# Grouped 128-channel product with GELU on eight cores: all transfers in one queue, in one-way stretches

## The edit

There are 16 tiles of 4096 columns and none smaller, and 12 slots in SBUF in place of the ring of 11. SyncE issues every load and every store, in one queue and in this order: loads 0 to 11, stores 0 to 7, loads 12 to 15, stores 8 to 15. A store is issued after its tile's four GELUs, a load into a used slot after the store that empties it has landed. The chunks, the PSUM slots and the work of TensorE, VectorE and ScalarE for a chunk stay as they are.

```diff
-FULL = 4096
-RAMP = [FULL // 8, FULL // 8, FULL // 4, FULL // 2]
-WIDTHS = RAMP + [FULL] * (COLUMNS // FULL - 2) + RAMP[::-1]
-RING = 11 * FULL
+WIDE = 4096
+TILES = COLUMNS // WIDE
+SLOTS = 12
+EMPTIED = 8
+REFILLED = TILES - SLOTS
 BANK = 512
 CHUNK = 2 * BANK
+CHUNKS = WIDE // CHUNK
...
-        ring = ctx.enter_context(nc.sbuf_tensor("ring", [C, RING], fp32))
+        slots = ctx.enter_context(nc.sbuf_tensor("slots", [C, SLOTS, WIDE], fp32))
...
+        def cells(t, first, width):
+            return slots[:, t % SLOTS, first:first + width]
...
         @block.sync
         def _(sp):
-            for t in range(TILES):
-                for u in freed_by(t):
-                    sp.wait_ge(tile_stored[u], DMA)
-                sp.dma_start(in_ring(t), dram_tile(x, t)).then_inc(tile_loaded[t], DMA)
+            def load(t):
+                sp.dma_start(slots[:, t % SLOTS, :], x[t]).then_inc(tile_loaded[t], DMA)
+
+            def store(t):
+                sp.wait_ge(gelu_ready, (t + 1) * CHUNKS)
+                sp.dma_start(out[t], slots[:, t % SLOTS, :]).then_inc(tile_stored[t], DMA)
+
+            for t in range(SLOTS):
+                load(t)
+            for t in range(EMPTIED):
+                store(t)
+            for t in range(SLOTS, SLOTS + REFILLED):
+                sp.wait_ge(tile_stored[t - SLOTS], DMA)
+                load(t)
+            for t in range(EMPTIED, TILES):
+                store(t)
             for t in range(TILES):
                 sp.wait_ge(tile_stored[t], DMA)
...
         @block.scalar
         def _(act):
             act.dma_start(weights[:, :], wc).then_inc(weights_loaded, DMA)
             for t in range(TILES):
...
                     act.wait_ge(sum_ready, n + 1)
-                    nc.scalar.activation(in_ring(t, first, width), in_ring(t, first, width),
+                    nc.scalar.activation(cells(t, k * CHUNK, CHUNK), cells(t, k * CHUNK, CHUNK),
                                          GELU).then_inc(gelu_ready, 1)
-                act.wait_ge(gelu_ready, n + 1)
-                act.dma_start(dram_tile(out, t), in_ring(t)).then_inc(tile_stored[t], DMA)
```

More of the change, by code:

```diff
@@ L19 @@
 COLUMNS = IMAGES * PIXELS
-FULL = 4096
-RAMP = [FULL // 8, FULL // 8, FULL // 4, FULL // 2]
-WIDTHS = RAMP + [FULL] * (COLUMNS // FULL - 2) + RAMP[::-1]
-STARTS = [sum(WIDTHS[:t]) for t in range(len(WIDTHS))]
-TILES = len(WIDTHS)
-RING = 11 * FULL
+WIDE = 4096
[3 more added lines that the diff above has]
+REFILLED = TILES - SLOTS
 BANK = 512
 CHUNK = 2 * BANK
+CHUNKS = WIDE // CHUNK
 PSUM_SLOTS = 4
 DMA = 16
[L36 to L47, removed]
 def build_program():
@@ L77, in build_program @@
         gelu_ready = sem("gelu_ready")
-        def in_ring(t, first=0, width=None):
-            start = STARTS[t] % RING + first
-            return ring[:, start:start + (WIDTHS[t] if width is None else width)]
+        def cells(t, first, width):
+            return slots[:, t % SLOTS, first:first + width]
         block = ctx.enter_context(nc.Block())
@@ L114, in _ @@
             for t in range(TILES):
-                for n, first, width in chunks_of(t):
+                for k in range(CHUNKS):
+                    n = t * CHUNKS + k
                     dve.wait_ge(product_ready, n + 1)
-                    nc.vector.tensor_tensor(in_ring(t, first, width), products[:, n % PSUM_SLOTS, 0:width],
-                                            in_ring(t, first, width), ADD).then_inc(sum_ready, 1)
+                    nc.vector.tensor_tensor(cells(t, k * CHUNK, CHUNK), products[:, n % PSUM_SLOTS, :],
+                                            cells(t, k * CHUNK, CHUNK), ADD).then_inc(sum_ready, 1)
         @block.scalar
@@ L151 @@
     for core, result in enumerate(results):
-        tiles = [result["out"][C * s:C * (s + w)].reshape(C, w) for s, w in zip(STARTS, WIDTHS)]
-        columns = np.concatenate(tiles, axis=1).reshape(C, IMAGES, PIXELS)
+        columns = result["out"].reshape(TILES, C, WIDE).transpose(1, 0, 2).reshape(C, IMAGES, PIXELS)
         out[core // GROUPS, :, core % GROUPS] = columns.transpose(1, 0, 2)
```

20 lines of the change are left out of this document (9 added, 11 removed).

## What the kernel has to compute

```python
# x: (8, 512, 128, 128) float32, wc: (4, 128, 128) float32
xr = jnp.transpose(x, (0, 2, 3, 1)).reshape(B, H, W, 4, 128)
out = jnp.einsum('bhwij,ijk->bhwik', xr, wc)
out = out.reshape(B, H, W, C).transpose(0, 3, 1, 2)
return jax.nn.gelu(x + out, approximate=False)
```

## Baseline

| what | before |
|---|---|
| time, median of 3 runs | 212.19 us |
| span of the profiled execution, slowest core (no time of its own is given beside the span) | 212.7 us |
| spans of the 8 cores | 211.1 to 212.7 us |
| busy: TensorE / VectorE / ScalarE | 152.0 (71%) / 78.7 (37%) / 69.4 (33%) us |
| moved by DMA, mean rate over the span | 67.23 MB, 316 GB/s |
| chain that ended last | TensorE 67%, another core or an unknown queue 20%, DMA 8% |
| 2 MB load, 2 MB store: median from issue to landing | 81.7 us, 41.2 us |
| idle time of TensorE, most of it ended by | 56.2 us, a load (49.9 us) |

### One profiled run, no edit

One profiled execution on the slowest core, in us unless ns is written; L12 is line 12 of the kernel. 1 busy time (PEld: TensorE's weight loads), 2 busy tenths in 40 slices (PEclk: granted clock), 3 DMA queues, 4 the chain that ended last, 5 costly groups with the idle time before them and its releaser, 6 DMA issues.

```text
span 212.7 us, 1013 instructions; the slowest of 8 cores (211.1 to 212.7 us)
## 1 busy us (share of the span) xinstructions
PE 152.0 (71%) x256; PEld 60.0 (28%) x256; DVE 78.7 (37%) x66; ACT 69.4 (33%) x67; POOL 0.2 (0%) x4
## 2 busy tenths in 40 slices
PE   1963999999691897918929689591995919966321
PEld 0221444444240342403313133240432404412000
DVE  0242375656262043621523515262242622651011
ACT  0423155454333033330421504343043431450111
POOL 0000000000000000000000000000000000000000
PEclk9996698888888578865876868887578876886755
DMA  5999999999999999999999999999999999999993
GB/s 118 290 318 332 334 321 309 373 320 351 310 327 320 333 322 302 327 336 317 323 311 345 323 317 327 320 342 314 323 327 320 327 337 332 332 322 305 344 336 153
DMA packets 6484, 67.23 MB, mean 316 GB/s; under 512 B 720, under 2 KB 848, under 8 KB 2384
## 3 DMA queue, kind: packets, MB, share of 16 engines
q1 hardware_dynamic: 3168, 33.56, 55.2%
q10 hardware_dynamic: 3312, 33.62, 42.4%
HBM read 33.62 MB, written 33.55 MB: 316 GB/s over the span
## 4 chain that ended last, share of the span: by engine, by line
PE 67%; another core or an unknown queue 20%; DMA 8%; issue 2%; DVE 1%; SPq 1%; ACT 0%; DVEq 0%; ACTq 0%
PE products L105 67%; DMA ring<-x 8%; DVE ring L117 1%; SPq L91 1%; ACT ring L127 0%; DVEq L116 0%; ACTq L126 0%
## 5 line engine op out<-in xcount | busy, mean ns | idle before, releaser
L105 PE MATMUL products<-ring,weights 128*128 128x512 f32 x256 | 152.0, 760 | 56.2 <-DMA ring<-x 49.9
L117 DVE TENSOR_TENSOR ring<-products,ring 128x1024 f32<-128x1024 f32 (+1 forms) x66 | 78.7, 1192 | 130.3 <-PE products L105 130.3
L127 ACT ACTIVATE ring<-ring 128x1024 f32<-128x1024 f32 (+1 forms) x66 | 68.1, 1031 | 132.7 <-DVE ring L117 132.2
L105 PEld LDWEIGHTS products<-ring,weights 128*128 128x128 f32 x256 | 60.0, 241 | 146.6 <-issue 146.6
L127 ACT ACT_TABLE_LOAD x1 | 1.3, 1283 | 7.6 <-DVE ring L117 7.6
L51 POOL MEMSET const-bfloat16-1.0<- 128x1 bf16 x1 | 0.1, 102 | 0.0
L51 POOL MEMSET const-uint8-127<- 128x1 uint8 x1 | 0.1, 102 | 0.0
L51 POOL MEMSET const-float32-1.0<- 128x1 f32 x1 | 0.1, 99 | 0.0
L51 POOL MEMSET const-float32-0.0<- 128x1 f32 x1 | 0.1, 98 | 0.5 <-issue 0.5
## 6 DMA issues: line engine op xcount, KB each, us to landing
ring<-x SPq DMA_DIRECT2D x14, 2048.0 KB, 81.7
out<-ring ACTq DMA_DIRECT2D x14, 2048.0 KB, 41.2
ring<-x SPq DMA_DIRECT2D x2, 1024.0 KB, 46.3
out<-ring ACTq DMA_DIRECT2D x2, 1024.0 KB, 23.6
ring<-x SPq DMA_DIRECT2D x4, 256.0 KB, 51.1
ring<-x SPq DMA_DIRECT2D x2, 512.0 KB, 48.4
out<-ring ACTq DMA_DIRECT2D x4, 256.0 KB, 10.3
out<-ring ACTq DMA_DIRECT2D x2, 512.0 KB, 19.0
```

The lines of the kernel that those rows point to most:

```text
L105: last = nc.tensor.matmul(products[:, n % PSUM_SLOTS, bank:bank + BANK], weights[:, :], in_ring(t, first + bank, BANK), start=True, stop=True)
L117: nc.vector.tensor_tensor(in_ring(t, first, width), products[:, n % PSUM_SLOTS, 0:width], in_ring(t, first, width), ADD).then_inc(sum_read ...
L127: nc.scalar.activation(in_ring(t, first, width), in_ring(t, first, width), GELU).then_inc(gelu_ready, 1)
```

## Forecast, written ahead of the run

The prediction took transfers to bound the kernel: loads 103.3 us plus stores 98.7 us make 202 us, with 3 us before the first byte and 1.5 us after the last 206.5 us, range 199 to 213.5.

## On the chip

The kernel now needs 3.0% less time.

The kernel after takes 206.54 us, median of 4 runs (206.51 to 206.58), against 212.78 us for the kernel before beside it (4 runs, 211.87 to 213.92). The ratio is 0.9704, 95% interval 0.9664 to 0.9744: faster by 3.0%. In the profiled execution the spans of the eight cores are 202.6 to 205.3 us.

The account below looks back on a forecast made before the run.

Parts of the forecast that it names:

- Transfers bound the kernel, and the new order starves nothing: Whole kernel: DMA engines always busy from 96 to 136 us at 324 GB/s; in the new queue order nothing waits for compute.
- Rate: loads at 325 and stores at 340 GB/s: One-way stretches: 33.56 MB each of loads and stores take 103.3 + 98.7 = 202 us.
- The windows that were taken for one-way: Kernel before: 18 to 22 us, mostly loads, 319 GB/s; 200 to 204 us, mostly stores, 348 GB/s.
- 3 us before the first byte: Start of the kernel: 3 us added to the 202 us of transfers, as the first load starts at 2.91 us.
- Ends: Tail and head: last 9 us move what takes 6.1, head loses about 1 more; 2.5 us given back, 209.7 us.
- The way to slower: Loads alone keep 55.2%, 117.4 us; stores alone gain nothing, 103.6 us; with 4.5 us of ends 225.5 us; slower 0.12.
- 1.5 us behind it: End of the kernel: 1.5 us after the last byte, added to the 202 us of transfers.

## Afterwards

### Why the prediction of 206.5 us held, and where its parts were off

The main cause of the gain is the direction of the traffic. With loads and stores flowing at once the cores move 324 to 327 GB/s each; with all loads and stores in one-way stretches loads run at 337 and stores at 353 to 355, and over the 180 us of the middle the rate is 342 instead of 326, worth 8.8 us, of which the end gives 1.4 back. The runs separate it from what changed beside it. With full tiles, 12 slots and two queues in both, one-way stretches took 206.03 us and both ways at once 211.04 us: 5.0 us for the direction alone. One-way stretches in one queue with the small tiles kept took 207.91 us; the whole change took 206.54 us and the kernel before about 212.8 us. The Trainium skill, "DMA: Bandwidth & Descriptors", section "Issuing engines are not separate DMA queues", says that DMAs from different engines run on the same 16 DMA engines and interleave; the two kernels with one-way stretches, 206.54 us with one queue and 206.03 us with two, agree.

The steps, one by one:

- *Transfers bound the kernel, and the new order starves nothing.* Right. The prediction had the stores of tiles 0 to 7 end near 131 us (they had landed by 131.9), TensorE through tile 7 by 96 us and through the last tile by about 182 us, each before its store was due. The DMA engines were busy for 0.99 to 1.02 of every stretch from 20 to 198 us, the last matmul ended at 175 us, and TensorE's 25 us without a tile cost nothing.
- *Rate: loads at 325 and stores at 340 GB/s.* The direction of the step was right; its sizes were too low and it had no term for the turns. Long loads run at 337 and long stores at 353 to 355. A turn from loads to stores gives a burst (388 to 410 GB/s for 8 to 10 us) and a turn from stores to loads takes more back (264 GB/s for 12 us, 310 for 22). One more turn each way cost 3.1 us: 209.67 us with five turns against 206.54 with three. For the sum that was luck. At 337 and 354 GB/s the two times 33.56 MB take 194.4 us, 7.6 us less than the 202 us of the prediction. Against that stand terms that the rate step had left out, estimated from the rows of core 0: about 2.1 us for the three turns, 2.0 us for the slow start (297 GB/s from 3 to 20 us) and 3.9 us for the ragged end, 8.0 us together.
- *The windows that were taken for one-way.* 18 to 22 us in the kernel before, mostly loads, showed 319 GB/s, but the same four microseconds of the one-way kernel, with loads alone, show 291 to 340 over its cores, and 10 to 20 us show 303 to 327, before the rate settles at 336 to 342. It was a window of the start, and four microseconds are short for a rate. 200 to 204 us, mostly stores at 348, was a fair guide to 353.
- *3 us before the first byte, from a load that starts at 2.91 us.* Misread, with little effect: that load is the fifth (it lands at 18.99 us, a 2 MB tile). SyncE issues the first at 1.07 us, and core 1 of the kernel before moves nothing until 2 us, 108 GB/s from 2 to 3 us and 353 from 3 to 4.
- *Ends: 2.5 us to be won, about 1 us of it at the head from leaving out small tiles.* Wrong in sign. The heads are alike (259 GB/s over the first 20 us before, 263 after, 0.2 us). Before lost 2.5 us at its end against its own middle rate; after loses 3.9 us. Its rate on core 0 falls from 393 to 352, 164 and 74 GB/s in the four windows of 2 us from 196 us on, and with small tiles at the end the same decay is there (71 GB/s on average in the last 7 us). The landing records show what it is: the 16 parts in which a transfer lands drift apart. On core 0 those of the first tile land within 1.4 us of each other, those of the last store from 199.6 to 204.7 us, with a mean of 201.6: on average a part was done 3.1 us before the last one, which is most of the 3.9 us. Over the cores the spread is 1.4 to 2.5 us for the first tile and 5.2 to 9.3 for the last store, and 8.0 us for the last small store of the kernel with small tiles (core 5). The cores themselves end within 2.7 us of each other. Why some parts fall behind is not shown.
- *The way to slower: loads alone keep the 55.2% of engine time that they had beside stores, 286 GB/s, and the kernel takes 225.5 us.* It did not happen. With each kind alone the shares were 51.2% and 46.0% (one-way stretches in two queues), with both together 55.3% and 41.3%. So loads alone took less engine time than beside stores and stores alone more, and the mixed shares are no price of either kind; that a load packet's time in mixed traffic holds waiting for stores would fit, and is not shown.

The direction of the change was foreseen for the right reason; the exact number came out because the errors cancel. The forecast had the last byte at 205 us (3 + 202) and 1.5 us behind it. At its middle rate core 0 would have moved its last 0.49 MB by 201.4 us, 3.6 us earlier; the ragged end took 3.9 us, and 1.3 us lie between the span of 205.3 us and the time of that run, 206.58 us. The reading of the Trainium skill that each core of a pair gets about 358 GB/s of HBM ("HBM Reference", section "Specifications (TRN2)") agrees with stores alone at 353 to 355 GB/s, and not with the turns: 403 to 420 GB/s from 78 to 86 us on all eight cores lies above it, and loads alone on core 0 stay 21 GB/s below it.

### What to carry to other kernels

When the DMA engines are busy all the time and the traffic is half loads and half stores, the direction is worth a try before anything on the compute engines: let SBUF fill with loads, then drain it, on all cores in the same order. Keep the stretches long, since one more turn there and back cost 3.1 us here, and see that no tile's compute comes later than its place in the queue. Price the last 5 us apart from the middle: here the parts of the last store landed over 5.2 to 9.3 us, and small tiles at the end did not help.

### What the runs showed of the hardware that was not expected

- At a turn from loads to stores all cores move far more than either kind alone for 6 to 10 us (403 to 420 GB/s over the cores from 78 to 86 us; 412 to 431 for 7 us in the kernel with five turns), and at the reverse turn far less for 10 to 12 us (264 to 300; 247 to 274 and 251 to 287 with five turns). It comes with one queue and with two, and also where the loads simply run out (375 GB/s from 170 to 180 us with both ways at once). No run shows the mechanism.
- The 16 parts of a transfer drift apart over a kernel, from 1.4 us between the first and the last part of tile 0 to 5.2 us for the last store on core 0 of after, and the rate decays over that time when nothing follows.
- The second stretch of loads never reached the rate of the first: 310 GB/s from 130 to 152 us against 337 from 20 to 78, on every core (305 to 317 against 336 to 342).
- The granted clock of TensorE was 0.81 from 20 to 78 us in after and 1.00 in the one-way kernel with two queues, and the times differ by 0.5 us: in this kernel, which the transfers bound, that difference in the clock did not show in the time.
